# Row norm, degree scaling and accumulator fill of the first convolution inside the first experts

### Which function is being tuned?

```python
x = x + _L0_ffn_ref(_layernorm(x, axis=-1)[None], ...)[0]      # first experts
x = x + _L1_gnn_ref(_layernorm(x, axis=-1), edge_index, ...)   # convolution

def _gcn_conv(x, W, row, col, n_nodes):       # row, col: edges and a loop on each node
    xl = x @ W.T
    deg = jax.ops.segment_sum(ones, col, num_segments=n_nodes)
    dis = jnp.where(deg > 0, deg ** (-0.5), 0.0)
    norm = dis[row] * dis[col]
    msg = xl[row] * norm[:, None]
    return jax.ops.segment_sum(msg, col, num_segments=n_nodes)
```

### Which lines change?

The stage `prepare_conv` is gone. Its norm, scaling and copy follow each group's output on VectorE in `experts0`, with a second root on GpSimd; the results go into one buffer each (xn2, xs), where the removed stage had two. The rows are taken from the output buffer and not read again. The degree power is GpSimd's first instruction in the stage. The edge list is read back at the stage's end, into the space of the list that was sent. Below is the core of the diff; lines that only move are shown unmarked.

```diff
@@ experts0: semaphores, buffers @@
+    rooted2, lnstep2, normed2, step2, powd, all_sent, returned, unpacked = (
+        sem(s) for s in "rooted2 lnstep2 normed2 step2 powd all_sent returned unpacked".split())
+    stored2 = sem("stored2")
...
+        ln2 = ln_buffers(lambda name, shape, dt: sb(f"{name}2", shape, dt))
+        xn2, xs = sb("xn2", [P, UNROLL, D], F32), sb("xs", [P, UNROLL, D], F32)
+        back = c.trio[:, :, :].rearrange("p w t -> p (w t)")[:, 0:2 * TD].rearrange("p (t w) -> p t w", w=2)
@@ experts0: sync @@
             def store(g, s):
                 sp.wait_ge(out, g + 1)
                 sp.dma_start(rows(c.x2, g, D), yo[:, s]).then_inc(stored[s], 16)
+                sp.wait_ge(normed2, g + 1)
+                sp.dma_start(rows(c.xn2, g, D), xn2[:, :, :]).then_inc(stored2, 16)
+                sp.dma_start(rows(c.t_x, g, D), xs[:, :, :]).then_inc(stored2, 16)
...
+            sp.sem_inc(stored2, 32)
...
             sp.wait_ge(stored[0], 16 * 5)
             sp.wait_ge(stored[1], 16 * 4)
+            sp.wait_ge(stored2, 32 * GROUPS + 32)
+            sp.wait_ge(all_sent, 1)
+            sp.dma_start(back[:, :, :], c.slots_dst[0:P * TD, :].rearrange("(p t) w -> p t w", p=P)).then_inc(returned, 16)
@@ experts0: gpsimd @@
         def _(pool):
+            pool.wait_ge(step2, 1)
+            pool.tensor_tensor(c.dis[:, :], c.deg[:, :], c.neghalf[:, 0:1].broadcast_to([P, TILES]), ALU.pow).then_inc(powd, 1)
+
             def body(g, s, j):
...
                 root(pool, c, lnstep, rooted, passed, g, ln[2], ln[3])
+                root(pool, c, lnstep2, rooted2, passed, g, ln2[2], ln2[3])
                 for k in range(2):
                     pool.wait_ge(sent[k], g * (16 * BATCH) + 16 * BATCH)
             groups(pool, body)
+            pool.sem_inc(all_sent, 1)
@@ experts0: vector @@
             dve.sem_inc(wready, 1)
+            dve.tensor_scalar(c.deg[:, :], c.deg[:, :], 1.0, None, ALU.add).then_inc(step2, 1)
+            dve.wait_ge(powd, 1)
+            dve.tensor_tensor(c.dis[:, TILES - 1:TILES], c.dis[:, TILES - 1:TILES], c.valid[:, 0:1], ALU.mult
+                              ).then_inc(step2, 1)
+            dve.wait_ge(step2, 2)
...
                 dve.tensor_tensor(yo[:, s], yo[:, s], xr[:, s], ALU.add).then_inc(step, 1)
                 dve.wait_ge(step, at + UNROLL + 4)
                 dve.sem_inc(out, 1)
+
+                dve.wait_ge(stored2, 32 * g + 32)
+                normalise(dve, lnstep2, rooted2, g, yo[:, s], xn2, *ln2, done=g * LN_STEPS)
                 dis = c.dis[:, bass.ds(g * UNROLL, UNROLL)].unsqueeze(2).broadcast_to([P, UNROLL, D])
+                dve.tensor_tensor(xs[:, :, :], xn2[:, :, :], dis, ALU.mult).then_inc(step2, 1)
+                dve.wait_ge(step2, 2 * g + 3)
                 dve.sem_inc(passed, 1)
                 dve.tensor_copy(c.acc[:, bass.ds(g * (UNROLL * D), UNROLL * D)],
+                                xs[:, :, :].rearrange("p k d -> p (k d)")).then_inc(step2, 1)
+                dve.wait_ge(step2, 2 * g + 4)
+                dve.sem_inc(normed2, 1)
             groups(dve, body)
             dve.wait_ge(returned, 16)
             dve.tensor_scalar(c.idx_d[:, 0:TD], back[:, :, 0], -1.0, float(ZROW), ALU.mult, ALU.add).then_inc(unpacked, 1)
@@ build @@
-            experts0(nc, c, ...)
-        with ExitStack() as conv:
             c.acc = conv.enter_context(nc.sbuf_tensor("acc_conv", [P, TILES * D], F32))
             c.idx_d = conv.enter_context(nc.sbuf_tensor("idx_d", [P, TD + RING], I32))
             c.loc_d = conv.enter_context(nc.sbuf_tensor("loc_d", [P, TD], F32))
-            prepare_conv(nc, c)
+            experts0(nc, c, ...)
             aggregate(nc, c, "conv1", c.t_x)
```

More of the change, by code:

```diff
@@ L1560, in body @@
                 dve.sem_inc(out, 1)
[L1561 to L1621, removed]
@@ L1622, in body @@
+                dve.wait_ge(stored2, 32 * g + 32)
+                normalise(dve, lnstep2, rooted2, g, yo[:, s], xn2, *ln2, done=g * LN_STEPS)
                 dis = c.dis[:, bass.ds(g * UNROLL, UNROLL)].unsqueeze(2).broadcast_to([P, UNROLL, D])
-                dve.tensor_tensor(xs[:, s], xn[:, s], dis, ALU.mult).then_inc(step, 1)
-                dve.wait_ge(step, 2 * g + 4)
+                dve.tensor_tensor(xs[:, :, :], xn2[:, :, :], dis, ALU.mult).then_inc(step2, 1)
+                dve.wait_ge(step2, 2 * g + 3)
@@ L1625, in body @@
                 dve.sem_inc(passed, 1)
                 dve.tensor_copy(c.acc[:, bass.ds(g * (UNROLL * D), UNROLL * D)],
-                                xs[:, s].rearrange("p k d -> p (k d)")).then_inc(step, 1)
-                dve.wait_ge(step, 2 * g + 5)
-                dve.sem_inc(normed, 1)
+                                xs[:, :, :].rearrange("p k d -> p (k d)")).then_inc(step2, 1)
+                dve.wait_ge(step2, 2 * g + 4)
+                dve.sem_inc(normed2, 1)
             groups(dve, body)
@@ L1715, in conv_hidden @@
         coef = sb("coef", [P, 5, FC], F32)
-        ag = sb("ag", [P, UNROLL, D], F32)
+        ag = c.trio[:, :, :].rearrange("p w t -> p (w t)")[:, 0:UNROLL * D].bitcast(F32).rearrange("p (k d) -> p k d", d=D)
         hid = sb("hid", [P, FC, UNROLL * P], F32)
@@ L2444, in build @@
         c.put, c.take, c.gate = sb("put", [P, TILES], I32), sb("take", [P, TILES], I32), sb("gate", [P, TILES], F32)
-        with ExitStack() as early:
-            c.trio = early.enter_context(nc.sbuf_tensor("trio", [EP, 3, EC], I32))
+        with ExitStack() as conv:
+            c.trio = conv.enter_context(nc.sbuf_tensor("trio", [EP, 3, EC], I32))
             with ExitStack() as att:
@@ L2459, in build @@
             choose_experts(nc, c, a["L0_ffn_Wr"], a["L0_ffn_br"])
-            experts0(nc, c, a["L0_ffn_W1"], a["L0_ffn_b1"], a["L0_ffn_W2"], a["L0_ffn_b2"], a["L0_ffn_gamma"],
-                     a["L0_ffn_beta"])
-        with ExitStack() as conv:
             c.acc = conv.enter_context(nc.sbuf_tensor("acc_conv", [P, TILES * D], F32))
@@ L2465, in build @@
             c.loc_d = conv.enter_context(nc.sbuf_tensor("loc_d", [P, TD], F32))
-            prepare_conv(nc, c)
+            experts0(nc, c, a["L0_ffn_W1"], a["L0_ffn_b1"], a["L0_ffn_W2"], a["L0_ffn_b2"], a["L0_ffn_gamma"],
+                     a["L0_ffn_beta"])
             aggregate(nc, c, "conv1", c.t_x)
```

### What does the profiler show before the change?

The page is one execution under the profiler, slowest core; times in us unless marked ns, Lnnn a source line. Parts: engine busy times, 40 slices in busy tenths (PEclk is TensorE's granted clock), DMA queues, the critical chain, the costliest instruction groups (busy, mean ns, idle before and its releaser), DMA issues. The chain is left out here.

```text
span 6598.0 us, 97071 instructions
## 1 busy us (share of the span) xinstructions
PE 4381.1 (66%) x18795; PEld 2945.5 (45%) x18795; DVE 3645.5 (55%) x7986; ACT 2029.4 (31%) x6928; POOL 3681.1 (56%) x3556
## 2 busy tenths in 40 slices
PE   3799962788888874992556566675556555427990
PEld 1455531566665553661334344344334443324660
DVE  7799973788888886235444444323444444530005
ACT  0588851577777771220000000131000000001221
POOL 0577774577777761573777777304777776020004
PEclk9999986788889995996776866788776777658995
DMA  2000001444444474114333333302333334232113
GB/s 105 1 1 1 1 24 58 122 119 121 120 119 120 121 107 144 46 51 133 101 102 103 102 102 102 56 17 84 102 102 103 103 102 90 89 129 94 66 58 123
DMA packets 451027, 567.92 MB, mean 86 GB/s; under 512 B 198910, under 2 KB 346494, under 8 KB 450710
## 3 DMA queue, kind: packets, MB, share of 16 engines
q0 software_dynamic: 154144, 359.82, 20.7%
q1 hardware_dynamic: 245769, 155.79, 8.3%
q10 hardware_dynamic: 51052, 51.61, 2.3%
HBM read 474.21 MB, written 99.17 MB: 87 GB/s over the span
## 5 line engine op out<-in xcount | busy, mean ns | idle before, releaser
L913 POOL DMA_INDIRECT conv_sent<-t_x,conv_few x1664 | 1624.7, 976 | 655.7 <-issue 461.1
L1670 PE MATMUL conv_sum<-conv_sent,conv_oh 128*128 128x256 f32 x3328 | 1252.0, 542 | 1038.6 <-DMA conv_sent<-t_x,conv_few 699.5
L1670 PEld LDWEIGHTS conv_sum<-conv_sent,conv_oh 128*128 128x128 f32 x3328 | 856.3, 270 | 1434.0 <-DVE acc_conv L1689 986.3
L1689 DVE TENSOR_TENSOR acc_conv<-acc_conv,conv_sum 128x256 f32 x1664 | 701.3, 421 | 1184.8 <-PE conv_sum L1670 822.1
L1001 POOL DMA_INDIRECT attend_rows<-t_h,attend_few x880 | 924.6, 1051 | 342.4 <-issue 267.4
L1101 ACT ACTIVATE attend_wr<-attend_rows,attend_wr 128x64 f32<-128x64 f32 x3520 | 863.3, 333 | 3.6
L288 POOL DMA_INDIRECT slots_dst<-sort_few x544 | 665.4, 1223 | 181.6 <-issue 156.1
L927 ACT COPY conv_few<-idx_d 128x4 int32 (+1 forms) x416 | 80.5, 193 | 2076.0 <-DMA conv_sent<-t_x,conv_few 2076.0
L1061 PE MATMUL attend_ps_sum<-attend_wr,attend_oh 128*128 128x260 f32 x1760 | 550.7, 443 | 101.6 <-DVE acc_heads L1207 101.5
L649 PE MATMUL sort_acc<-sort_masks,sort_l 128*128 128x440 f16 x3128 | 613.4, 348 | 5.7
L1132 DVE TENSOR_REDUCE attend_pmax<-attend_ps_max 128x4 f32<-128x1024 f32 x440 | 536.7, 1220 | 5.3 <-PE attend_ps_max L1038 3.0
(11 more groups left out here) (478 smaller groups left out, 6127.2 us busy)
## 6 DMA issues: line engine op xcount, KB each, us to landing
attend_line<-locals SPq DMA_DIRECT2D x110, 256.0 KB, 3.4
conv_sent<-t_x,conv_few POOLq DMA_INDIRECT x1664, 2.7
experts_w<-in_L_ffn_w_dram SPq DMA_DIRECT2D x16, 1024.0 KB, 9.9
attend_rows<-t_h,attend_few POOLq DMA_INDIRECT x880
slots_dst<-sort_few POOLq DMA_INDIRECT x544, 2.1
slots_in<-zeros SPq DMA_DIRECT2D x1, 8192.0 KB
experts_x<-slots_in SPq DMA_DIRECT2D x8, 1024.0 KB, 5.9
slots_out<-experts_y POOLq DMA_DIRECT2D x8, 896.0 KB, 10.5
```

Of the source, the lines that this page charges most:

```text
L913: pool.indirect_dma_start(out=ring[:, QUAD * h + k, :], out_offset=None, in_=table[:, :], in_offset=bass.IndirectOffsetOnAxis(ap=few[:, h, ...
L1670: pe.matmul(ps_sum[:, QUAD * (k % 2) + m, 0:D], oh[:, QUAD * k + m, :], sent[:, QUAD * k + m, :], start=True, stop=True).then_inc(scattere ...
L1689: dve.tensor_tensor(here, here, ps_sum[:, QUAD * (k % 2) + m, 0:D], ALU.add).then_inc(added, 1)
```

### What were the times without the change?

| what | value |
|---|---|
| time, median of 3 runs | 6620.33 us (6613.57 to 6631.97) |
| profiled execution, its own time | 6599.63 us |
| its span | 6598.0 us |
| GpSimd's first send in `experts0` starts | 2622.36 us |
| `experts0` weights scaled and ready (VectorE) | 2639.35 us |
| one send in `experts0` on GpSimd, mean of 238 | 1.05 us |
| degree power on GpSimd, in `prepare_conv` | 8.18 us |
| TensorE busy, 2850 to 2950 us (`experts0`) | 96.23 us |
| GpSimd busy, 2850 to 2950 us | 71.88 us |
| VectorE busy, 2850 to 2950 us | 33.70 us |
| TensorE busy, 3031 to 3129 us (`prepare_conv`) | 0.00 us |
| VectorE busy, 3031 to 3129 us | 66.14 us |

### Faster or slower?

The edit hardly moved the run time (-0.31%).

The changed kernel takes 6598.51 us (median of 13 runs, 6590.38 to 6601.8) against 6616.70 us of the kernel before (median of 13 runs, 6608.46 to 6633.26). The ratio is 0.9969, with a 95% interval of 0.9961 to 0.9977. That is 18.2 us or 0.31% less.

What follows compares the result with a forecast made beforehand. Experts stage bound by GpSimd: about 104 us at stake, six longer periods cost 58 to 66, and the last group's tail, stores and list follow; convolution 13 to 21 us earlier, most likely 18, giving 6602 us, range 6583 to 6619.

Steps and rivals of the forecast that it cites:

- The stage that goes: Between the experts' arithmetic ending near 3030.4 us and the convolution's start at 3134.64: about 104 us at stake.
- GpSimd becomes the bound: Experts stage: in-order root chain of 16.0 us plus the remaining loop, 62.6 to 63.9 us a group; six periods cost 58 to 66 more.
- VectorE itself had room: Experts stage: VectorE and TensorE have room for the second norm, scaling and copy moved behind each group; GpSimd has not.
- The start: Experts stage's start: GpSimd starts late, behind weights and degree power, but 35.12 us of slack lets the first root keep its time.
- The end: After the last copy: 7.5 us for stores and stage switch, about 6 us more for the slot list's read and unpacking.
- Sends held at their slow length all through: GpSimd's 238 sends all at 1.73 us instead of mean 1.05 lose 162 us, near 6765 us; slower overall 0.08.
- The hidden wait: If GpSimd's waits in the experts stage stayed hidden: gain near 80 us, 6540 us; no chance of its own given.
- the credit for faster sends: GpSimd's sends slowed to 1.73 us beside VectorE's wide operations should shrink; credited 1.3 us a group at most.

### Why was the prediction right, and where its sum was slightly off?

The main cause: the change takes away a stage of 104 us between two others. Part of its work still stands behind the last group, so the way from the last group's first root to the convolution gets 79.6 us shorter. 62.3 us of that are given back, because GpSimd waits 13 us a group for VectorE with its sends stuck behind the wait, and a group takes 63.3 us and not 52.9. The kernel went from 6616.70 to 6598.51 us, a ratio of 0.9969 (0.9961 to 0.9977). The prediction was 6602 us, 18 less than the 6620.33 known then; 18.2 less was measured. That the two agree to 0.2 us is luck: the interval of the ratio allows 15 to 26 us, and the two profiles give 16.5. The right direction and size came out of a sum of two large terms, so each is looked at. Beside the three kernels that were run in addition, the kernel before took 6602.00 us.

- **The stage that goes.** The prediction put the time from the end of the experts' arithmetic to the convolution at 104 us (3030.4 to 3134.64 us). That was read from the trace and needed no guess. TensorE had 0.00 us of work from 3031 to 3129 us.
- **GpSimd becomes the bound.** The prediction said that the second root can't start before VectorE has applied the first norm, done gamma, beta and residual and taken the statistics, and that a queue worked in order keeps the next sends behind it: 16.0 us from the start of one root to the end of the other, then 47.9 us or up to 1.3 less, 62.6 to 63.9 us a group. Measured: 15.99 us (1.52, 12.99 and 1.48), 47.3 us for the rest, 63.3 us a group against 52.9 before. Over six groups this is 62 us, inside the 58 to 66 that were named. TensorE fell from 96.23 to 81.60 us of work in 100, and it now waits 36.3 us in all for VectorE to empty PSUM, the memory that takes its sums. That VectorE itself had room was right too: with the second root moved down among the next group's sends, VectorE is busy 52.48 us of 100 and TensorE 96.24. The Trainium skill says on the page "PSUM — Partial Sum Buffer", section "Engine vs sequencer instructions", that the queues of ScalarE, VectorE and GpSimdE are strict FIFO; the trace agrees, in that no send starts in the 12.99 us between the roots.
- **The proof that it is the wait.** Moving the second root behind the 11th send of the next group, with all work and all stores kept, brought 63.3 us a group down to 53.8 and the kernel to 0.9878 (0.9861 to 0.9894) of the one before: 6523.10 against 6602.00 us, a gain of 79 us. What keeps that loop 0.9 us a group above the 52.9 is the load beside the sends: those of a group take 38.8 us there against 35.5 in the changed kernel. Putting a wait of 9.4 us a group alone into GpSimd's program of the kernel before, with no work added, made it 20.3 us slower (1.0032, 1.0020 to 1.0043), though TensorE was done 28 us before the last root there.
- **The start.** GpSimd now starts its sends at 2660.19 us, behind the weights and the degree power of 8.15 us, 9.6 us after the weights are ready; before, it had started 15.9 us ahead of them. The prediction held that GpSimd's 35.12 us of waiting ahead of its first root would cover this, and that the root would keep its time. It did: 12.66 us of the wait are left, and counted from the router's step the root comes 0.7 us later. Counted from the weights, it comes after 65.8 us and not 63.2. The degree power is not the reason: the kernel with the wait alone, which has none there, shows 66 us too, and its first block of TensorE work took 26.84 us, in the changed kernel 26.41, against 24.32 in the profile before. In that block the granted clock was 1.00 before and 0.92 after.
- **The end.** The prediction had 7.5 us for stores and stage switch and about 6 for the list, 13.5 in all. Measured: 13.2 us from the end of the last copy to the convolution. With the list read ahead of the stores it was 7.5.
- **The rivals.** Sends held at their slow length all through, near 6765 us, didn't come: their mean went from 1.05 to 1.03 us. The hidden wait, near 6540 us, didn't come either. With the second root moved down among the sends, the kernel gained 79 us, where about 80 had been named for hidden waits.

The least certain term was the credit for faster sends. Up to 1.3 us a group was allowed and 0.6 came (47.9 to 47.3). The idea behind it held: the three sends a group that took 1.73 to 1.76 us beside VectorE's wide operations are down to 0.96, 2.4 us in all. But VectorE's new scaling and copy hold up one send by 1.5 us (2.45 us), which the prediction didn't count, and the late send beside VectorE's next work got slower by 0.2 us. The sum of the stage, counted from the router, is 16.5 us less in the two profiles against 18.2 in the medians. The interval of the ratio, 15 to 26 us, holds both, so the 1.7 us between them are not clear of noise.

### What carries over to other kernels?

When work is folded into another stage, the question is not only whether the engines have idle time, but where in each queue the new instruction stands and what is behind it. A short instruction that waits for another engine costs up to its whole wait, less the slack ahead of it, if the engine has a long row of unrelated work to issue; place it that far down the row that its input is ready. Count an engine's loop with its waits in order before trusting its busy share: GpSimd was busy 71.88 us of 100 before the change, and only 60.93 while it was the bound.

### What did the runs show of the hardware that was not expected?

An indirect send on GpSimd takes 0.96 us, and more beside some operations of VectorE. It depends on the operation how much. In the kernel before, beside VectorE's wide operations on two SBUF inputs (timeline of VectorE, then of GpSimd):

```profile
2706.63 2.02 DVE L1554 TENSOR_TENSOR experts_yo<-experts_yo,experts_gam 128x1792 f32<-128x1792 f32 x1
2708.69 2.02 DVE L1556 TENSOR_TENSOR experts_yo<-experts_yo,experts_bet 128x1792 f32<-128x1792 f32 x1
2710.75 2.02 DVE L1558 TENSOR_TENSOR experts_yo<-experts_yo,experts_xr 128x1792 f32<-128x1792 f32 x1
```

```profile
2709.79 1.75 POOL L1461 DMA_INDIRECT slots_dst<-experts_few  x1 [0.30 <-issue]
```

The send that starts inside the second of them ends at 2711.54, 0.83 us after that operation's end at 2710.71 and well inside the third one, so it doesn't wait for VectorE to fall idle. In the changed kernel, beside the scaling and the copy (VectorE, then GpSimd):

```profile
2734.99 2.02 DVE L1588 TENSOR_TENSOR experts_xs<-experts_xn,dis 128x1792 f32<-128x1792 f32 x1
2737.27 1.09 DVE L1591 COPY acc_conv<-experts_xs 128x1792 f32 x1 [0.25 <-DVE experts_xs L1588]
```

```profile
2736.03 2.45 POOL L1477 DMA_INDIRECT slots_dst<-experts_few  x1 [0.30 <-issue]
```

The send ends at 2738.48, 0.12 us after the copy. The Trainium skill, page "SBUF — State Buffer", section "A bandwidth-pool intuition that's wrong (but worth ruling out)", says that a send issued by GpSimd beside VectorE's copy is blocked until that copy ends plus about 115 ns; the 0.12 us here agree. The longer ends beside the operations on two inputs are only observed here; no run took them apart.
